# Cross-attention of a decoder layer: two batch rows' output products on 64 columns each, their queries on 64 array rows each, and the first norm in two parts

### Which function is being tuned?

```python
x = _layernorm(x + mixer(x, ...))                      # x: (16, 64, 512)
# cross-attention, channels c = 64 tokens' rows of x, n = 512, 8 heads of 64
qh = einsum('bcn,oc->bon', x, Wq).reshape(b, 8, 64, -1)
kh = einsum('bcn,oc->bon', ctx, Wk).reshape(b, 8, 64, -1)
vh = einsum('bcn,oc->bon', ctx, Wv).reshape(b, 8, 64, -1)
qh = softmax(qh, axis=-2) * SCALE
kh = softmax(kh, axis=-1)
context = einsum('bhdn,bhen->bhde', kh, vh)
out = einsum('bhde,bhdn->bhen', context, qh).reshape(b, 512, -1)
out = einsum('bcn,oc->bon', out, Wo) + bo[None, :, None]
norm = maximum(sqrt(sum(out * out, axis=1, keepdims=True)), 1e-12)
x = _layernorm(x + out / norm * g * sqrt(64))
x = _layernorm(x + ffn(x, ...))
```

### Which lines change?

`mt` loses its zero columns and has 64 columns for each batch row; the two rows' output products go to the columns (and PSUM partitions) 0 to 63 and 64 to 127, in turn for each channel block, and now come once per pair of tiles. The query weight loses its zero rows: batch row `j` multiplies on array rows 64j to 64j + 63. Both tiles' queries of a pair are issued together, ahead of transposes that they followed before. The clearings of `mt` and `wq_pad` on GpSimd go, and so does the wait for them. The ring of transposed queries `eq_t` grows from 2 to 4. The first norm is written in two parts (columns 0 to 127, then the rest), and the first pair of queries waits for the first part only. In one step of VectorE's loop the reciprocal comes before the subtraction.

```diff
@@ -39,6 +39,7 @@
 HALVED = range(1, DUOS - 3)
 GATED, GATES = 4, 3
 FILL, WARM = 2, 4
+X1_PARTS, EQRING = [slice(0, 128), slice(128, 512)], 4
 X2_HALVES = [slice(0, 256), slice(256, 512)]
 LN_EPS, RMS_EPS = 1e-5, 1e-6
 NORM_SCALE = 2.0 ** 20
@@ -118,7 +119,7 @@
         decay = sb("decay", [P, DRING, BC, GH, L], F32, loop_mem)
         prod = sb("prod", [P, PRING, GH, P], F32, loop_mem)
         assert (DRING + PRING) * GH * P <= KC * FF
-        mt = [sb(f"mt{j}", [P, KC, P]) for j in range(BC)]
+        mt = [sb(f"mt{j}", [P, KC, 64]) for j in range(BC)]
         x1 = sb("x1", [P, H])
         bn, mv, rstd = sb("bn", [P, KC, 6]), sb("mv", [P, 2]), sb("rstd", [P, 1])
 
@@ -133,8 +134,8 @@
         c2 = [sb(f"c2{j}", [P, H], F32, late_mem) for j in range(BC)]
         cs = [sb(f"cs{j}", [P, H], F32R, late_mem) for j in range(BC)]
         kdiag, gt = sb("kdiag", [P, KC, P], F32R, late_mem), sb("gt", [P, H], F32, late_mem)
-        wq_pad = sb("wq_pad", [P, BC, H], F32, late_mem)
-        sb("win_rest", [P, KC * 2 * DI - 11 * H - SRING * GH * L])
+        wq_rows = sb("wq_rows", [P, H], F32, late_mem)
+        sb("win_rest", [P, KC * 2 * DI - 10 * H - SRING * GH * L])
 
 
         scan_mem = whole.enter_context(ExitStack())
@@ -164,7 +165,7 @@
         scan_mem.close()
 
         xq, eq = sb("xq", [P, QRING, H]), sb("eq", [P, 2, H])
-        eq_t = sb("eq_t", [P, 2, KC, P])
+        eq_t = sb("eq_t", [P, EQRING, KC, P])
         qm, qz, qr = sb("qm", [P, 2, HEADS]), sb("qz", [P, 2, HEADS]), sb("qr", [P, 2, HEADS])
         u2, usq, rn = sb("u2", [P, H]), sb("usq", [P, H]), sb("rn", [P, H])
         x2t_hi, x2t_lo = sb("x2t_hi", [P, KC, P], F32R), sb("x2t_lo", [P, KC, P], F32R)
@@ -189,8 +190,7 @@
             for n in loads:
                 engine.wait_ge(landed[n], 16 * parts.get(n, 1))
 
-        const_step, const_done, pad_done, wdt_zero = (
-            sem("const_step"), sem("const_done"), sem("pad_done"), sem("wdt_zero"))
+        const_step, const_done, wdt_zero = sem("const_step"), sem("const_done"), sem("wdt_zero")
         neg_step, ones_r_done, wk_hi_done, wk_lo_done, g8_done = (
             sem("neg_step"), sem("ones_r_done"), sem("wk_hi_done"), sem("wk_lo_done"), sem("g8_done"))
         proj_full, tap0_done, conv_step, xs_done = (
@@ -292,9 +292,8 @@
             for j in range(BC):
                 for r in range(2):
                     load(f"ctx{j}", c2[j][64 * r:64 * r + 64, :], ctx[j])
-            sp.wait_ge(pad_done, 1)
             for j in range(BC):
-                load("wq", wq_pad[64 * j:64 * j + 64, j, :], wq)
+                load("wq", wq_rows[64 * j:64 * j + 64, :], wq)
 
             sp.wait_ge(out_full, 1)
             sp.wait_ge(att_full, len(ATT))
@@ -334,7 +333,6 @@
             pool.memset(decay[:, :, :, :, :].rearrange("p r b n l -> p (r b n l)"), 0.0)
             pool.memset(ucat[:, :, :], 0.0)
             for j in range(BC):
-                pool.memset(mt[j][:, :, :], 0.0)
                 ins = pool.memset(ctx1[j][:, :, 64:65], 1.0)
             ins.then_inc(const_step, 1)
 
@@ -406,8 +404,6 @@
                         halve(s // BC - 1)
                 if s == 2 * NH * BC:
                     load_ffn("gw", gw, gate_w)
-                    pool.wait_ge(gate_full, 2)
-                    pool.memset(wq_pad[:, :, :], 0.0).then_inc(pad_done, 1)
             pool.wait_ge(prod_used, DUOS)
             load_ffn("uw", uw, up_w)
 
@@ -582,13 +578,13 @@
 
             def queries_by_channel(t):
                 act.wait_ge(eq_t_full, t + 1)
-                if t >= 2:
-                    act.wait_ge(ao_full, t - 1)
-                act.activation(eq_t[:, t % 2, :, :], bank[2 + t % 2][:, :].rearrange("p (c t) -> p c t", c=KC),
+                if t >= EQRING:
+                    act.wait_ge(ao_full, (t - EQRING) // BC + 1)
+                act.activation(eq_t[:, t % EQRING, :, :], bank[2 + t % 2][:, :].rearrange("p (c t) -> p c t", c=KC),
                                ACT.Copy).then_inc(eq_t_done, 1)
 
             def attention_out(c):
-                act.wait_ge(ao_full, BC * (c + 1))
+                act.wait_ge(ao_full, c + 1)
                 to = slice(c * P, (c + 1) * P)
                 if c == 0:
                     need(act, "bo")
@@ -608,7 +604,7 @@
                 act.wait_ge(rz_done, 2 * j + c + 1)
                 for k in range(2):
                     for r in (0, 64):
-                        ins = act.activation(mt[j][r:r + 64, 2 * c + k, 64 * j:64 * j + 64],
+                        ins = act.activation(mt[j][r:r + 64, 2 * c + k, :],
                                              held[r:r + 64, k * (P + 1) + r:k * (P + 1) + r + 64], ACT.Copy,
                                              scale=rz[r:r + 64, 2 * c + k:2 * c + k + 1])
                 ins.then_inc(free, 1)
@@ -783,7 +779,7 @@
                         dve.wait_ge(rz_done, c + 1)
                         for r in (0, 64):
                             ins = dve.tensor_tensor(
-                                mt[j][r:r + 64, 2 * c:2 * c + 2, 64 * j:64 * j + 64], two[r:r + 64, :, r:r + 64],
+                                mt[j][r:r + 64, 2 * c:2 * c + 2, :], two[r:r + 64, :, r:r + 64],
                                 rz[r:r + 64, 2 * c:2 * c + 2].unsqueeze(2).to_broadcast([64, 2, 64]), ALU.mult)
                         ins.then_inc(free, 1)
 
@@ -834,7 +830,8 @@
             dve.bn_stats(bn[:, 0, :], x1[:, :]).then_inc(ln_step, 1)
             dve.wait_ge(ln_step, 1)
             dve.bn_aggr(mv[:, :], bn[:, 0, :]).then_inc(ln_step, 1)
-            layernorm(0, x1[:, :], x1[:, :], x1_done)
+            for some in X1_PARTS:
+                layernorm(0, x1[:, some], x1[:, some], x1_done)
 
             def queries_held(t):
                 return q_ps[t % len(q_ps)][:, :].rearrange("p (h d) -> p h d", h=HEADS)
@@ -889,13 +886,15 @@
                     query_maxima(t)
                 if 2 <= t < TILES + 2:
                     query_sums(t - 2)
+                if t == TILES - 1:
+                    invert_sums(t - 2)
                 if t < TILES:
                     subtract_maxima(t)
                 if t == 1:
 
                     for c in range(2):
                         keys("mat", BC - 1, c)
-                if 2 <= t < TILES + 2:
+                if 2 <= t < TILES + 2 and t != TILES - 1:
                     invert_sums(t - 2)
                 if t == TILES + 1:
                     last_queries()
@@ -1184,9 +1183,12 @@
 
             def queries(t):
                 c, j = t // BC, t % BC
+                if t == BC:
+                    pe.wait_ge(x1_done, len(X1_PARTS))
                 if t >= len(q_ps):
                     pe.wait_ge(q_sub, t - len(q_ps) + 1)
-                pe.matmul(q_ps[t % len(q_ps)][:, :], x1[:, c * P:(c + 1) * P], wq_pad[:, j, :],
+                rows = slice(64 * j, 64 * j + 64)
+                pe.matmul(q_ps[t % len(q_ps)][:, :], x1[rows, c * P:(c + 1) * P], wq_rows[rows, :],
                           start=True, stop=True).then_inc(q_full, 1)
 
             def queries_by_channel(t):
@@ -1201,18 +1203,18 @@
                                       ident[:, :])
                 mm.then_inc(eq_t_full, 1)
 
-            def attention_out(t):
-                c, j = t // BC, t % BC
-                pe.wait_ge(eq_t_done, t + 1)
-                if t == 0:
+            def attention_out(c):
+                pe.wait_ge(eq_t_done, BC * (c + 1))
+                if c == 0:
 
                     att_read(pe, f"mat0.{BC - 1}")
                     att_read(pe, f"mat1.{BC - 1}")
-                if j == 0 and c >= 2:
+                if c >= 2:
                     pe.wait_ge(u2_done, c - 1)
                 for k in range(KC):
-                    mm = pe.matmul(att_ps[c % 2][:, 0:P], mt[j][:, k, :], eq_t[:, t % 2, k, :],
-                                   start=(j == 0 and k == 0), stop=(j == BC - 1 and k == KC - 1))
+                    for j in range(BC):
+                        mm = pe.matmul(att_ps[c % 2][64 * j:64 * j + 64, 0:P], mt[j][:, k, :],
+                                       eq_t[:, (BC * c + j) % EQRING, k, :], start=(k == 0), stop=(k == KC - 1))
                 mm.then_inc(ao_full, 1)
 
             def norms(c):
@@ -1227,8 +1229,9 @@
             need(pe, "wq")
             pe.wait_ge(x1_done, 1)
             for t in range(TILES + 7):
-                if t < TILES:
-                    queries(t)
+                if t < TILES and t % BC == 0:
+                    for b in range(BC):
+                        queries(t + b)
                 if t == 1:
                     for c in range(2):
                         keys("mat", BC - 1, c)
@@ -1237,8 +1240,8 @@
                         pe.matmul(prep_ps[:, :], ones[:, :], x1[:, :], start=True, stop=True)
                 if 4 <= t < TILES + 4:
                     queries_by_channel(t - 4)
-                if 5 <= t < TILES + 5:
-                    attention_out(t - 5)
```

(2 more changed lines are left out.)

### What does the profiler show before the change?

The page is one execution under the profiler, slowest core; times in us unless marked ns, Lnnn a source line. Parts: engine busy times, 40 slices in busy tenths (PEclk is TensorE's granted clock), DMA queues, the critical chain, the costliest instruction groups (busy, mean ns, idle before and its releaser), DMA issues.

```text
span 171.8 us, 3115 instructions; the slowest of 8 cores (169.0 to 171.8 us)
## 1 busy us (share of the span) xinstructions
PE 139.2 (81%) x828; PEld 108.5 (63%) x828; DVE 107.9 (63%) x209; ACT 91.3 (53%) x251; POOL 87.1 (51%) x96
## 2 busy tenths in 40 slices
PE   0099968699349499989999999899798988999960
PEld 0098957487338288756775888535478945889860
DVE  0007745669169999973999974249988443445462
ACT  1104566989891569792865720025858635144521
POOL 7911207999715999999979994202546000000000
PEclk9999999999957969999999999999999999999997
DMA  3799930799600199900000000099999920000001
GB/s 83 225 275 317 324 51 8 254 246 322 163 0 0 40 314 262 307 0 0 0 4 0 0 0 4 0 296 284 309 287 323 398 97 2 0 4 0 0 0 61
DMA packets 7072, 22.58 MB, mean 131 GB/s; under 512 B 3296, under 2 KB 3824, under 8 KB 6032
## 3 DMA queue, kind: packets, MB, share of 16 engines
q1 hardware_dynamic: 5440, 11.28, 22.8%
q0 software_dynamic: 864, 11.01, 20.3%
q10 hardware_dynamic: 752, 0.10, 0.4%
HBM read 22.12 MB, written 0.27 MB: 130 GB/s over the span
## 4 chain that ended last, share of the span: by engine, by line
PE 50%; DVE 15%; issue 12%; DMA 8%; POOL 6%; ACT 5%; DVEq 1%; SPq 1%; ACTq 0%; POOLq 0%
PE bank L1266 7%; PE bank L1057 7%; PE bank L969 5%; PE bank L1031 4%; PE bank L1066 4%; DMA win<-in_w_in 4%; PE bank L1110 4%; DMA wk_raw<-in_wk 4%; DVE state L737 4%; PE bank L1214 3%; PE bank L1189 3%; PE bank L1289 3%; POOL diag_lo L362 2%; DVE xs L673 2%; PE bank L1200 1%
## 5 line engine op out<-in xcount | busy, mean ns | idle before, releaser
L380 POOL TENSOR_TENSOR prod<-state,c_all 128x512 f32<-128x512 f32 x31 | 40.4, 1325 | 8.1 <-DVE state L737 7.5
L513 ACT ACTIVATE decay<-dt,neg_a 128x126 f32<-128x126 f32 x128 | 38.9, 389 | 6.5 <-DVE state L737 6.4
L737 DVE TENSOR_TENSOR_SCAN state<-decay,bank 128x512 f32<-128x512 f32 x32 | 37.8, 1206 | 3.3 <-PE bank L1031 3.0
L1031 PE MATMUL bank<-diag_hi,du_t 128*128 128x512 f32 x32 | 17.0, 530 | 7.9 <-DVE du_t L728 5.1
L1057 PE MATMUL bank<-prod,ident 128*128 128x128 f32 x160 | 22.2, 289 | 0.0
L1057 PEld LDWEIGHTS bank<-prod,ident 128*128 128x128 f32 x160 | 21.0, 205 | 1.7 <-issue 1.5
L969 PE MATMUL bank<-xt,win 128*128 128x128 f32 x64 | 10.0, 322 | 9.1 <-DMA win<-in_w_in 9.0
L673 DVE SCALAR_TENSOR_TENSOR xs<-bank,cw,xs 128x126 f32<-128x126 f32 (+2 forms) x24 | 6.8, 340 | 15.1 <-ACT xs L452 14.6
L387 POOL TENSOR_TENSOR prod<-prod 128x512 f32<-128x512 f32 x12 | 15.3, 1274 | 1.7
L969 PEld LDWEIGHTS bank<-xt,win 128*128 128x128 f32 x64 | 9.4, 234 | 9.2 <-issue 9.2
L1031 PEld LDWEIGHTS bank<-diag_hi,du_t 128*128 128x128 f32 x32 | 6.3, 197 | 12.2 <-issue 11.9
(11 more groups left out here) (168 smaller groups left out, 294.5 us busy)
## 6 DMA issues: line engine op xcount, KB each, us to landing
win<-in_w_in SPq DMA_DIRECT2D x8, 512.0 KB, 12.9
gw<-in_gate_w POOLq DMA_DIRECT2D x2, 1792.0 KB, 13.6
uw<-in_up_w POOLq DMA_DIRECT2D x2, 1792.0 KB, 13.5
dw<-in_down_w POOLq DMA_DIRECT2D x2, 1792.0 KB, 19.9
wout<-in_w_out SPq DMA_DIRECT2D x1, 2048.0 KB, 13.6
c_all<-c_rows SPq DMA_DIRECT2D x1, 1024.0 KB, 6.7
gs_bc<-in_gate_s SPq DMA_DIRECT2D x1, 896.0 KB, 15.2
c<-in_ctx SPq DMA_DIRECT2D x4, 128.0 KB, 5.2
```

The source lines that it names most:

```text
L380: pool.tensor_tensor(prod[:, q % PRING, :, b * L:(b + 1) * L], state[:, u % SRING, :, :], c_all[:, h * GH:(h + 1) * GH, b * L:(b + 1) * L] ...
L513: ins = act.activation(decay[:, q % DRING, :, n, 1:L], dt[:, d, :].rearrange("p (b l) -> p b l", b=BC)[:, :, 1:L], ACT.Exp, scale=neg_a[:, ...
L737: dve.tensor_tensor_scan(state[:, u % SRING, :, :].rearrange("p n l -> p (n l)"), decay[:, q % DRING, b, :, :].rearrange("p n l -> p (n l) ...
L1031: mm = pe.matmul(to[:, :], du_t[:, pair_slot(p), d % 2, b, :], diag[:, b, h * GH:(h + 1) * GH, :].rearrange("p n l -> p (n l)"), start=(di ...
```

### How fast was the old version?

| what | value |
|---|---|
| time, median of 3 | 173.42 us (173.12 to 173.54) |
| the profiled execution | 173.36 us, span of its slowest core 171.8 us |
| spans of the eight cores | 169.0 to 171.8 us |
| granted clock, mean per core | 0.962 to 0.977 |
| PE busy over the span | 139.2 us (81%) |
| DVE busy | 107.9 us (63%) |
| ACT busy | 91.3 us (53%) |
| POOL busy | 87.1 us (51%) |
| output products L1214 | 8.5 us busy, 64 records |
| queries L1189 | 7.8 us busy, 16 records |
| transposes L1200 | 4.9 us busy, 32 records |

### Faster or slower?

The kernel now needs 1.2% more time.

The changed kernel takes 175.27 us (median of 6, 174.87 to 176.6) against 173.27 us for the kernel before in the same comparison: a ratio of 1.0119 with a 95% interval of 1.0081 to 1.0156. It is slower by about 2 us, or 1.2%.

A forecast was written before the change was run, and what follows sets the result against it. From 113 us on, VectorE (softmax tiles) and TensorE (tail) were taken to set the attention stage's pace in turn. Gains of 1.6 us (tail) and 0.5 us (VectorE's waits) sum to 2.1 us, giving 171.3 us, between 170.4 and 172.8.

The forecast's parts named there:

- strongest counter-case: Attention stage: with less work TensorE's clock falls; two stretches cost 2 x 1.7 us, giving 174.7 us; chance of slower 0.07.
- The tail: Last tiles' output products on TensorE: each pair costs about 1.1 us instead of 1.8 to 2, two on path; 1.6 us gained.
- VectorE's waits: VectorE in the attention stage: queries in time, earlier reciprocal feeding GpSimd sooner, last product's transpose wait shorter; 0.5 us gained.
- The norm in two parts: First norm: splitting it brings next to nothing, as TensorE is held by context products until the norm is done.
- The clearings: GpSimd's clearings of padded weights: removing them brings nothing, as GpSimd then waits for VectorE.

### Why was the prediction wrong?

Predicted were 171.3 us (170.4 to 172.8), faster with a chance of 0.84; measured were 175.27 us against 173.27 us.

**The main cause is TensorE's clock.** In the changed kernel the two rows' queries run side by side (1.13 us for a pair instead of 1.96 us), and tile 5's queries (there are eight tiles, 0 to 7, in pairs) wait for VectorE with the two filling products, whose only use is to keep TensorE busy, behind them. So TensorE has less work and idle times of 0.30 and 0.83 us between 114 and 121 us, where it had none in the kernel before until its filling products were done at 121.2 us. On five of eight cores its clock then fell from 1.00 to 0.50. On the slowest core one query product and the two filling products ahead of the first transposes took 2.04 and 3.78 us instead of 1.09 and 1.98 us, and VectorE waited 2.66 us for queries. In the same execution of the same program, the stretch from the first norm's statistics to the second's took 27.91 us on a core that kept its clock and 30.72 us on the slowest one. Before it was 28.75 to 28.78 us on every core. So the clock cost 2.81 us there and the rest of the change gave 0.85 us: a net 1.96 us, and the time rose by 2.0 us. That these two come so near is partly chance, as the cores also reach the first norm at different times: the two profiled executions themselves lie 1.55 us apart (173.36 and 174.91 us). With the two filling products moved ahead of the waiting queries, no core fell to 0.50 in this stretch and the kernel took 172.52 us, 0.9938 of the kernel before (0.9899 to 0.9978). As 0.9938 / 1.0119 = 0.982, that one move is worth 1.8% of the changed kernel.

The Trainium skill (TensorE: Matmul & The Clock Gate, What's actually happening) describes a gate with two levels, 1.2 and 2.4 GHz, that follows the engine's recent activity, in windows that run free of the kernel, so that the same program can fare differently. These traces agree: same program, same gaps, three cores at 1.00 and five that fell to 0.50. Why these five and not the others is not shown by any run here.

**The step that failed: the clock was named and then waved away.** The prediction gave this very route as its strongest counter-case (174.7 us) but only a chance of 0.07, with the argument that the filling products stay and that the other engines feed TensorE every 2 us. The feeding did go on: tile 4's and tile 5's query products start 1.92 us apart on the slowest core (118.07 and 119.99 us), and the clock fell between them. And the filling products stay in the program but not in their place: before, they followed tile 4's queries at once and bridged the time until the first transposes; after, they stand behind tile 5's queries, which wait. Behind a wait they did not prevent the fall, and once the clock had fallen they ran at half rate in the way of real work. The price was sized near enough, 3.4 us for two stretches at a clock of 0.66, as between 60 and 65 us of the kernel before, against the 2.81 us found; the step that was wrong is the reason for thinking it would not be paid. Taking both filling products out of the changed kernel let the clock fall on all eight cores and was still about 1.2% better than leaving them there (1.0002 against 1.0119 of the kernel before).

**The order itself was not the cause.** The kernel before with only its queries in pairs started its first transposes 1.35 us later, with clock 1.00 on all cores, and took 173.73 us, a ratio of 1.0006 (0.9974 to 1.0038) to the kernel before.

**The tail was mis-sized: 1.6 us expected, 0.2 us found.** The prediction put two pairs of output products on the path, each cheaper by about 0.8 us. The rate was right: a pair takes 1.1 us. Most of the saving is not on the path, though. From the start of VectorE's last product to ScalarE's last square the kernel before needed 5.22 us (132.58 to 137.80), the changed one at full clock 5.03 us (128.82 to 133.85). Before, the first product of each pair ran while TensorE would have waited for the next tile anyhow; in the last pair only the second one (136.57) stands behind ScalarE's last copy. Core 2 of the kernel before:

```profile
135.19 1.06 PE L1214 MATMUL bank<-eq_t,mt 128*128 128x128 f32 x8
...
136.57 1.13 PE L1214 MATMUL bank<-eq_t,mt 128*128 128x128 f32 x8
...
137.80 0.37 ACT L595 ACTIVATE usq<-bank,bo_sb 128x128 f32<-128x128 f32 x1 [0.47 <-PE bank L1214]
```

A pair must wait for its second tile, so the last one stands whole behind that copy and the one ahead of it whole between the last two sets of transposes (1.02 us there, where a single product took 0.89). And TensorE now idles for ScalarE's squares. Core 0 of the changed kernel, clock 1.00:

```profile
129.10 0.46 PE L1226 MATMUL bank<-usq,blocks 128*128 128x128 f32 x2 [0.82 <-ACT usq L591]
129.40 0.60 PE L1202 MATMUL bank<-ident,eq 128*128 128x128 f32 x4
...
129.93 1.09 PE L1216 MATMUL bank<-eq_t,mt 128*64 128x128 f32 x16
...
130.95 0.66 PE L1202 MATMUL bank<-ident,eq 128*128 128x128 f32 x4
...
132.66 1.09 PE L1216 MATMUL bank<-eq_t,mt 128*64 128x128 f32 x16 [0.21 <-ACT eq_t L583]
...
133.85 0.37 ACT L591 ACTIVATE usq<-bank,bo_sb 128x128 f32<-128x128 f32 x1 [0.54 <-PE bank L1216]
```

With the queries of the changed kernel issued one tile at a time, the stretch was 28.64 us on every core, 0.11 us less than before. On top of the moved filling products, putting each pair of products behind the next transposes made the stretch 0.89 us longer (28.79 against 27.90), as a norm product then waited for a square ahead of the last pair. What the best order would give was not tried.

**VectorE's waits: right at full clock.** 0.5 us was expected, mainly from queries that come in time. Where the clock fell this was lost: VectorE waited up to 2.85 us for queries. At full clock VectorE's last product starts 19.51 us after the first norm's statistics instead of 20.16 us, a gain of 0.65 us, and VectorE waits for no queries after the first. What the earlier reciprocal gives of that was not measured alone.

**The norm in two parts: as forecast, next to nothing.** TensorE is held by the context products until the norm is written, in both kernels, and VectorE's first maxima start 2.86 us after the first norm's statistics before and 2.90 us after.

**The clearings: a small miss.** They were expected to bring nothing, as GpSimd waits for VectorE behind them. It does, for 0.52 us, but the clearing took 0.97. From the end of GpSimd's issue of the gate weights' load, which stood just ahead of the clearing of the query weight, to its product for the keys (`kdiag`) it took 4.98 to 5.00 us before and 4.68 to 4.70 us after, on all eight cores. A gain of 0.3 us fits that the runs at full clock came out somewhat better than their stretches alone would say, but it was not isolated, and their intervals do not separate it.

### What carries over to other kernels?

Where a change takes work from TensorE, list its idle times afterwards and look at what stands in front of each filling product: here the filling helped where it could start at once, right behind the last real product, and was a burden behind a wait. On several cores, compare a stretch between two fixed marks core by core with its granted clock; the spread shows a fallen clock that a mean over the whole run hides, and the slowest core pays for it. Products that run side by side save time on the path only if both inputs are there early enough: a pair that waits for its second tile gives back what the first one used to hide.

### What did the runs show of the hardware?

- Idle times of 0.30 and 0.83 us, with 64-row queries running side by side around them, let the clock fall on five of eight cores; a gap of 0.73 us among full-row queries did not on any of eight, and gaps of 2.02 and 0.66 us with full-row queries did on four of eight. Each is one execution.
- Two products of 64 rows each, on different rows of the array, run side by side: four records in 1.13 us against 1.96 us for four full-row ones. The Trainium skill (TensorEngine Tiling (Array Packing), Theoretical Speedup) gives up to 2 times for a dimension of 64 or less. Here it was 1.7 times.
- A single 64-row query product takes 1.09 to 1.12 us against 1.02 to 1.10 us with full rows: halving the rows of one product alone saves nothing.
